# Attention heads in pairs on TensorE: scores that alternate between two heads, three scores banks, eight slots for w

## The edit

TensorE takes the heads two at a time. It makes the scores of heads 2p and 2p+1 in four matmuls that alternate between the two (their rows in `stack` are different strips of 32), then turns the w of the two heads four places back (three before). The values product of a quad moves ahead of the transposes of its step. Scores go round three banks in place of two, w has eight slots in place of four. To free the bank, pv and the turned output share one bank, each a half of it, and the values product that starts a new group of eight heads now also waits for `attn` of the group before. normed2 becomes a view of `squares`. The side work on ScalarE, VectorE and TensorE moves by one head in several places; ScalarE's copy of o_sb now stands ahead of the exponential of its step.

```diff
-        score_bank, turned_bank = bank[0:2], bank[2:4]
-        pv_bank, ot_bank, front_bank, tail_bank = bank[4:8]
+        score_bank, turned_bank = (bank[0], bank[1], bank[4]), bank[2:4]
+        pv_bank, ot_bank = bank[5][:, 0:S], bank[5][:, S:2 * S]
+        front_bank, tail_bank = bank[6:8]
...
-        w = sb("w", [P, ZR, QT, S])
+        WR = 8
+        w = sb("w", [P, WR, QT, S])
...
-        normed2 = sb("normed2", [P, GT, D])
+        normed2 = squares[:, :].rearrange("p (t d) -> p t d", t=GT)
...
-        CLOSING = 3
+        CLOSING = 4
+        SB = len(score_bank)
+        HP = H // 2
...
+        def pairs(engine, pair_step):
+
+            for p in range(HP):
+                pair_step(0, p, True, False, True)
+            with engine.Fori(1, B - 1) as b:
+                for p in range(HP):
+                    pair_step(b, p, True, True, True)
...
# VectorE, head_step
-                            z[:, h % ZR, qt, :], score_bank[h % 2][:, qt * S:(qt + 1) * S],
+                            z[:, h % ZR, qt, :], score_bank[h % SB][:, qt * S:(qt + 1) * S],
...
-                if (prev and h == 6) or (own and h == 14):
+                if (prev and h == 7) or (own and h == 15):
...
-                if nxt and h == 7:
+                if nxt and h == 6:
                     make_h_t(b + 1)
...
# ScalarE, head_step
+                if (prev and h == 4) or (own and h == 12):
+                    pair = b * PAIRS + (h - 4) // 8 - 1
+                    act.wait_ge(s_pv, 2 * (pair + 1))
+                    at_least(act, s_oT, pair)
+                    act.activation(o_sb[:, :], pv_bank[:, :], ACT.Copy).then_inc(s_o, 1)
...
# TensorE
+            def score_pair(b, p):
+
+                n, g = b * H + 2 * p, p // 2
+                if p % 2 == 0:
+                    if g < QUADS - 1:
+                        pe.wait_ge(s_rep, (QUADS - 1) * b + g + 1)
+                    else:
+                        pe.wait_ge(s_rep_last, b + 1)
+                at_least(pe, s_z, n if p == 0 else n - 1)
+                for qt in range(QT):
+                    for h in (2 * p, 2 * p + 1):
+                        part = stack[32 * (h % HT):32 * (h % HT + 1), g, :, :]
+                        last = pe.matmul(score_bank[h % SB][:, qt * S:(qt + 1) * S],
                                          part[:, 0, qt * P:(qt + 1) * P], part[:, 1, :], start=True, stop=True)
+                        if qt == QT - 1:
+                            last.then_inc(s_score, 1)
+
+            def turn_pair(b, p):
+
+                for h in (2 * p, 2 * p + 1):
+                    m = b * H + h - CLOSING
+                    slot = (h - CLOSING) % WR
                     pe.wait_ge(s_w_sub, m + 1)
                     at_least(pe, s_p, m - 1)
...
+            def weigh_values(b, p):
+
+                quad, octet = b * QUADS + (p - 4) // 2, b * PAIRS + (p - 4) // 4
+                g = ((p - 4) // 2) % QUADS
+                pe.wait_ge(s_p, HT * (quad + 1))
+                if g % 2 == 0:
+                    at_least(pe, s_o, octet)
+                    at_least(pe, s_at, octet)
...
+            def pair_step(b, p, own, prev, nxt):
+
+                if own:
+                    score_pair(b, p)
+                if (prev and p in (0, 2)) or (own and p in (4, 6)):
+                    weigh_values(b, p)
+                if (own and p >= 2) or (prev and p < 2):
+                    turn_pair(b, p)
+                for h in (2 * p, 2 * p + 1):
+                    rest_of_head(b, h, own, prev, nxt)
...
-            batches(pe, head_step)
+            pairs(pe, pair_step)
```

More of the change, by code:

```diff
@@ L306, in batches @@
                 head_step(B, h, False, True, False)
+        def pairs(engine, pair_step):
[4 more added lines that the diff above has]
+                    pair_step(b, p, True, True, True)
+            for p in range(HP):
+                pair_step(B - 1, p, True, True, False)
+            for p in range(CLOSING // 2):
+                pair_step(B, p, False, True, False)
         N1 = E * HC
@@ L437, in head_step @@
                 n = b * H + h
-                ready, turned = counted(pool, n + 1), counted(pool, n - ZR + 1)
+                ready, turned = counted(pool, n + 1), counted(pool, n - WR + 1)
                 pool.wait_ge(s_consts, 2)
@@ L443, in head_step @@
                 for qt in range(QT):
-                    sub = pool.tensor_scalar(w[:, h % ZR, qt, :], z[:, h % ZR, qt, :], -1.0,
+                    sub = pool.tensor_scalar(w[:, h % WR, qt, :], z[:, h % ZR, qt, :], -1.0,
                                              z_max[:, h % ZR, qt:qt + 1], ALU.mult, ALU.add)
@@ L670, in head_step @@
                     last.then_inc(s_z, 1)
-                if (prev and h == 6) or (own and h == 14):
-                    pair = b * PAIRS + (h - 6) // 8 - 1
-                    m = PAIRS - 1 if h == 6 else 0
-                    turned = ot_bank[:, 0:S].rearrange("p (t j c) -> p t j c", t=QT, j=HT)
+                if (prev and h == 7) or (own and h == 15):
+                    pair = b * PAIRS + (h - 7) // 8 - 1
+                    m = PAIRS - 1 if h == 7 else 0
+                    turned = ot_bank[:, :].rearrange("p (t j c) -> p t j c", t=QT, j=HT)
                     dve.wait_ge(s_oT, pair + 1)
@@ L678, in head_step @@
                     dve.wait_ge(s_rc, pair + 1)
-                    if h == 14:
+                    if h == 15:
                         at_least(dve, s_aT_ps, b)
@@ L764, in head_step @@
                         front_mean_var(0)
-                    if h == 6:
+                    if h == 8:
+                        dve.wait_ge(s_sq, B * (HC + 1))
                         front_normed(0)
@@ L770, in head_step @@
                     if h == 10:
-                        dve.wait_ge(s_sq, B * (HC + 1))
                         front_h2(0)
@@ L887, in head_step @@
             def head_step(b, h, own, prev, nxt):
[L888 to L892, removed]
+                if own and h in (0, 2):
+                    evacuate_stack(b, 1 + h // 2)
+                if (prev and h == 4) or (own and h == 12):
[3 more added lines that the diff above has]
+                    act.activation(o_sb[:, :], pv_bank[:, :], ACT.Copy).then_inc(s_o, 1)
+                if (own and h >= 4) or (prev and h < 4):
+                    n = b * H + h - 4
+                    slot = (h - 4) % PR
                     act.wait_ge(s_t, n + 1)
                     if slot % HT == 0:
-                        at_least(act, s_pv, b * QUADS + (h - 3) // HT - 1)
+                        at_least(act, s_pv, b * QUADS + (h - 4) // HT - 1)
                     act.activation(probs[:, slot, :, :],
-                                   turned_bank[(h - 3) % 2][:, :].rearrange("p (k q) -> p k q", k=QT),
+                                   turned_bank[h % 2][:, :].rearrange("p (k q) -> p k q", k=QT),
                                    ACT.Exp, scale=-1.0).then_inc(s_p, 1)
[L900 to L904, removed]
                 if own and h in (5, 6):
@@ L923, in head_step @@
                                    ACT.Copy).then_inc(s_w2h, 1)
-                if prev and h == 8:
+                if prev and h == 9:
                     act.wait_ge(s_aT_ps, b)
@@ L928, in head_step @@
                                    bias=cols[:, C_BV:C_BV + 1]).then_inc(s_aT, 1)
-                if prev and h == 10:
+                if prev and h == 11:
                     act.wait_ge(s_y, b)
@@ L944, in head_step @@
                         front_hi(0)
-                if not own and h == 2:
+                if not own and h == 3:
                     act.activation(silu_first[:, :], cols[:, 0:1], ACT.Silu)
@@ L1078, in front_mask @@
                 last.then_inc(s_mask_ps, 1)
[L1080 to L1093, removed]
-                                         part[:, 0, qt * P:(qt + 1) * P], part[:, 1, :], start=True, stop=True)
[L1095 to L1099, removed]
+            def score_pair(b, p):
[10 more added lines that the diff above has]
+                        last = pe.matmul(score_bank[h % SB][:, qt * S:(qt + 1) * S],
+                                         part[:, 0, qt * P:(qt + 1) * P], part[:, 1, :], start=True, stop=True)
+                        if qt == QT - 1:
[4 more added lines that the diff above has]
+                    slot = (h - CLOSING) % WR
                     pe.wait_ge(s_w_sub, m + 1)
@@ L1104, in head_step @@
                             at = kt * S + qt * P
-                            last = turn(turned_bank[(h - 3) % 2][:, at:at + P],
-                                        w[:, slot, qt, kt * P:(kt + 1) * P])
+                            last = turn(turned_bank[h % 2][:, at:at + P], w[:, slot, qt, kt * P:(kt + 1) * P])
                     last.then_inc(s_t, 1)
[L1108 to L1122, removed]
@@ L1123, in head_step @@
-                if (prev and h == 5) or (own and h == 13):
-                    pair = b * PAIRS + (h - 5) // 8 - 1
```

(26 more changed lines are left out.)

## What the kernel has to compute

```python
h = _layernorm(x, axis=-1) * (1 + ca) + sa
# attention
scores = jnp.einsum('bhqd,bhkd->bhqk', Q, K) / math.sqrt(D_K)
scores = scores + _rel_bias_matrix(rel_bias, S)[None]
attn = jax.nn.softmax(scores, axis=-1)
out = jnp.einsum('bhqk,bhkd->bhqd', attn, V)
...
x = x + ga * _L0_attn_ref(h, ...)
h = _layernorm(x, axis=-1) * (1 + cb) + sb
# feed-forward: for each expert i of 8
h = xm @ W1.T + b1[i]
h = h * jax.nn.sigmoid(h)
out = out + mask * (h @ W2.T + b2[i])
...
x = x + gb * _L0_ffn_ref(h, ...)
```

## Baseline

| | us |
|---|---|
| median of 3 runs (lowest, highest) | 414.91 (411.15, 415.88) |
| span of the profiled execution | 411.7 |
| TensorE matmuls busy | 400.0 |
| TensorE weight loads busy (beside the matmuls) | 297.0 |
| VectorE busy | 330.7 |
| ScalarE busy | 306.8 |
| GpSimd busy | 191.9 |

### One profiled run, no edit

How to read it: one execution, slowest core, us unless ns; L and a number is a source line. 1 busy time by engine, 2 the same in 40 slices (tenths; PEclk the granted TensorE clock), 3 DMA queues, 4 the chain that set the end, 5 groups by cost and what they waited for, 6 DMA issues and landing times.

```text
span 411.7 us, 9018 instructions
## 1 busy us (share of the span) xinstructions
PE 400.0 (97%) x2401; PEld 297.0 (72%) x2401; DVE 330.7 (80%) x1117; ACT 306.8 (75%) x557; POOL 191.9 (47%) x330
## 2 busy tenths in 40 slices
PE   8799999999999999999999999999999999999993
PEld 7566666766766766766667878787878878788882
DVE  4747778787887877877976798889898988988884
ACT  2347586776858677685768978898889878888883
POOL 5546677677767768676850122122212221221224
PEclk9758999999999999999999999999999999999998
DMA  8910111101111110111004000320002200131000
GB/s 243 336 53 1 54 53 51 51 14 37 51 51 51 51 41 10 51 51 53 0 2 175 33 0 2 103 103 27 0 1 104 102 25 0 37 144 53 0 0 26
DMA packets 18919, 23.07 MB, mean 56 GB/s; under 512 B 1192, under 2 KB 15536, under 8 KB 17872
## 3 DMA queue, kind: packets, MB, share of 16 engines
q1 hardware_dynamic: 18896, 22.80, 17.0%
HBM read 21.68 MB, written 1.11 MB: 55 GB/s over the span
## 4 chain that ended last, share of the span: by engine, by line
PE 93%; DVE 3%; ACT 2%; issue 1%; POOL 0%; POOLq 0%; DVEq 0%; ACTq 0%
PE bank L1000 24%; PE bank L1196 20%; PE bank L1184 20%; PE bank L1093 14%; PE bank L1118 8%; PE bank L1028 2%; PE bank L1013 2%; DVE normed L593 1%; PE bank L1135 1%; PE bank L1149 1%; PE bank L1070 1%; DVE h_lo L790 0%; DVE h_hi_rest L785 0%; DVE band L815 0%; DVE qk_parts L526 0%
## 5 line engine op out<-in xcount | busy, mean ns | idle before, releaser
L444 POOL TENSOR_SCALAR w<-z,z_max 128x256 f32<-128x256 f32 x256 | 128.7, 514 | 62.2 <-issue 52.6
L666 DVE CUSTOM_DVE_ANT_0 z<-bank,band 128x256 f32<-128x256 f32 x256 | 98.1, 420 | 43.0 <-issue 33.4
L963 ACT ACTIVATE z<-bank,cols,w_scale 128x512 f32<-128x512 f32 x128 | 99.3, 777 | 21.5 <-PE bank L1184 21.1
L897 ACT ACTIVATE probs<-bank 128x512 f32<-128x512 f32 x128 | 76.3, 597 | 50.7 <-PE bank L1000 49.1
L1000 PE MATMUL bank<-ident,w 128*128 128x128 f32 x512 | 86.9, 294 | 0.3 <-ACT probs L897 0.3
L482 POOL TENSOR_TENSOR band<-band 128x512 f32<-128x512 f32 x24 | 32.7, 1364 | 107.8 <-DVE band L815 107.8
L1000 PEld LDWEIGHTS bank<-ident,w 128*128 128x128 f32 x512 | 55.7, 144 | 18.4 <-issue 1.7
L1093 PE MATMUL bank<-stack 32*128 32x256 f32 x256 | 65.7, 336 | 0.8 <-ACT stack L869 0.5
L1093 PEld LDWEIGHTS bank<-stack 32*128 32x128 f32 x256 | 38.9, 189 | 28.3 <-issue 18.6
L790 DVE TENSOR_TENSOR h_lo<-z,qk_parts 128x512 fp32r<-128x512 f32 x64 | 43.7, 690 | 18.0 <-ACT qk_parts L970 17.2
L790 DVE TENSOR_TENSOR h_lo<-z,h_hi_rest 128x512 fp32r<-128x512 f32 x64 | 55.8, 906 | 2.2 <-ACT h_hi_rest L970 1.5
(11 more groups left out here) (134 smaller groups left out, 598.2 us busy)
## 6 DMA issues: line engine op xcount, KB each, us to landing
probs<-mask_rows SPq DMA_DIRECT2D x8, 1024.0 KB, 4.7
w_raw<-in_w_v_dram SPq DMA_DIRECT2D x16, 256.0 KB, 2.9
band<-in_rel_ext_dram SPq DMA_DIRECT2D x4, 768.0 KB, 8.2
w_t<-in_w_in_hid_dram SPq DMA_DIRECT2D x8, 256.0 KB, 2.7
w_t<-in_w_hid_out_dram SPq DMA_DIRECT2D x8, 256.0 KB, 3.1
x_sb<-in_x_dram SPq DMA_DIRECT2D x1, 896.0 KB, 6.5
out_dram<-x_sb SPq DMA_DIRECT2D x3, 256.0 KB, 2.3
wmod_sb<-in_wmod_dram SPq DMA_DIRECT2D x1, 384.0 KB, 3.6
```

Source lines behind the costliest of these rows:

```text
L444: sub = pool.tensor_scalar(w[:, h % ZR, qt, :], z[:, h % ZR, qt, :], -1.0, z_max[:, h % ZR, qt:qt + 1], ALU.mult, ALU.add)
L666: last = dve.tensor_tensor_reduce(z[:, h % ZR, qt, :], score_bank[h % 2][:, qt * S:(qt + 1) * S], band[:, h, last_key:last_key + S][:, ::- ...
L897: act.activation(probs[:, slot, :, :], turned_bank[(h - 3) % 2][:, :].rearrange("p (k q) -> p k q", k=QT), ACT.Exp, scale=-1.0).then_inc(s ...
L963: act.activation(hidden[:, t % HR, :], bank[t % 2][:, :], ACT.Silu, bias=cols[:, C_B1 + t:C_B1 + t + 1], scale=w_scale[:, e, t % HC:t % HC ...
```

## Measured

New time over old: 0.9722, so faster.

The kernel after takes 402.66 us (median of 5 runs, 400.28 to 403.37) against 413.38 us of the kernel before in the same comparison (5 runs, 411.15 to 415.88): a ratio of 0.9722, 95% interval 0.9673 to 0.9771, or about 11 us less.

A forecast was written before the change was run, and what follows sets the result against it. The prediction took TensorE to bound the attention stage. Pairing heads gains 28 us; waits for attn cost some 8 us, VectorE and lumps another 6, net 14 us saved: 401 us, range 391 to 413.

The forecast's parts named there:

- TensorE bounds the stage: Attention stage: TensorE, busy for all 25.00 us of the stretch, sets the time until another engine takes over.
- The gain of a pair: Scores of two heads on TensorE: 0.75 us in place of 1.18, 0.43 us per pair, 28 us over 64 pairs.
- the block with its entry: Scores of a pair on TensorE: 0.17 us of entry plus 0.45 to 0.75 us, taken as 0.75 in all.
- The entry into the 32-row form: TensorE between transposes and scores: a drain of 0.17 us each time, 0.59 us less about 0.42; once per pair.
- The wait for attn: First quad's values product on TensorE waits for VectorE's attn: 0.6 us, half where a batch opens; some 8 us in all.
- The 14 us put on all waits: Cost set against the gain in attention: some 8 us for attn and another 6 us for VectorE and lumps.
- in lumps: Pairs deliver work to VectorE unevenly; with VectorE at 80%, leaving 5 us per 25, another 6 us of cost.
- The way to the other side: Scores matmuls on two row strips don't overlap: only the drain is saved, 11 us, waits take 14; 418 us.
- Faster by over 1%: Outcome for the whole kernel's time, chance 0.74; within 1% had 0.15 and slower 0.11.

## Looking back

### Why the prediction was right in its outcome, and where its sum was off

The prediction was 401 us, with a range of 391 to 413 us and faster as the likely outcome; 402.66 us was measured. The main cause of the measured outcome: the scores of two heads now cost one block on TensorE, and a block of four matmuls takes the 0.43 us of a block of two, because matmuls whose rows lie on two strips of 32 run at once. With the saved entry into such blocks that is worth 4.5 us a batch where nothing waits, and waits for attn and for probs, 2.5 us a batch together, with some smaller ones, leave 1.47 us of it (24.40 to 22.93 us a batch).

- **TensorE bounds the stage, so time off its stream comes off the end.** This held for the kernel before, which had TensorE busy for all of a 25 us stretch. It held only in part for the gain: after the change TensorE idles 4.06 of 25 us.
- **The gain of a pair, taken as 0.43 us, 28 us in all, was sized too small.** Measured is 0.56 us (two heads from 2.02 to 1.46 us), 36 us over 64 pairs as an estimate. With both heads of a pair put on one strip the block took 0.67 us; so the overlap of strips is 0.24 us of the 0.56. The other 0.32 come from sharing one block (0.17 us) and from one way from transposes to scores in place of two (0.15 us). The range that the prediction gave for the block with its entry, 0.62 to 0.92 us, was too high: it is 0.43 us plus an entry.
- **The entry into the 32-row form, read as 0.17 us of drain, was misread.** In the kernel before four transposes needed 0.49 us until another full-width operation began (102.96 to 103.45 us in the trace), not 0.42, and 0.59 until scores began: the entry is 0.10 us. In the trace 0.42 us is the busy time of their weight loads, not the distance between starts.
- **The wait for attn was foreseen, with half its size.** The prediction put attn 2.5 us after the scores and TensorE there after 1.9 us, a wait of 0.6 us. Attn ended 2.7 us after them (its reciprocal and multiplies take 0.64 us, not the 0.56 of the prediction), TensorE arrived after 1.68 us since its scores were cheaper than assumed, and 0.25 us more passed between the end of attn and the product: 1.25 us.
- **The wait for probs was missed; this is the step that failed.** Before, the product of a quad stood behind the transposes of its step; the change puts it ahead of them, and ScalarE's exponential of the quad's last head stands behind two splits of 1.27 us. The prediction looked at VectorE alone. With the splits moved behind that exponential alone, the wait of 1.25 us was gone, a batch took 22.41 us and the kernel 399.14 us.
- **The 14 us put on all waits** (8 for attn, 6 for VectorE and for pairs that deliver work "in lumps") compare with about 3 us a batch (4.5 less 1.47), as an estimate 24 us in all, of which attn and probs are 10 us each. The two errors, 8 us too little gain and 10 us too little cost, nearly cancel. That the time came close is luck in part; the sum was not right in its terms.
- **The way to the other side, 418 us if strips don't overlap,** does not hold either: with both heads on one strip the kernel took 408.44 us, still below the 415.07 us of the kernel before beside it. Sharing a block pays without any overlap.
- **Chances.** Faster by over 1% had 0.74, and it came. The waits do not add up one by one, which the prediction's sum took them to do. With the product put back behind the transposes, both waits before it went and a batch fell by only 0.23 us of 2.5, since TensorE then waited 1.2 us for exponentials ahead of the transposes and 0.7 us for v_wide. With two scores banks and no wait for attn a batch took 23.06 us, as waits for z came instead.

### What to carry to other kernels

In this kernel scores matmuls with a contraction of 32 rows are best issued in blocks whose heads lie on different strips: the second head then rides in the time of the first (0.43 us for four, against 0.67 us on one strip). Before such a step is priced, ask of each other engine where the last result that the step needs stands in its own order: here an exponential behind 1.27 us of side work cost as much as the shared bank. A wait that is removed on the tightest engine need not be paid out in full; here 0.52 us of 1.25 came through in one case and 0.23 of 2.5 in another.

### What the runs showed of the hardware

Two scores matmuls on two strips start almost together: in one block of the kernel after, the records start at 115.876 and 115.880 us, and the next two at 116.099 and 116.103 us. The Trainium skill, page "TensorE: Matmul & The Clock Gate", section "The mechanism", says that matmuls on different row groups of the array start about 4 ns apart; the trace agrees, with 3 or 4 ns in 63 of 64 blocks.

Not expected was that the order of writing made no difference. With both matmuls of one head written ahead of both of the other, the block still took 0.43 us and two matmuls started within 6 or 7 ns, though two on one strip start 0.22 us apart in the kernel before. The scores semaphore shows why: it is raised by the second and the fourth matmul as written, but by the third and the fourth to start, in all 64 blocks. So the third matmul as written started ahead of the second, which lay on a strip in use. The same section of the Trainium skill says that matmuls start and end strictly in program order; the order of writing is not the one that this trace shows. That the gap of the first two is 6 or 7 ns in 63 of 64 blocks, and 3 or 4 ns when written in alternation, speaks for the engine having passed over the second one; that the program was put in another order before it ran is not ruled out by any run.

With all four on one strip of rows, the starts in one block are 91.945, 92.168, 92.286 and 92.403 us: the second comes 0.22 us after the first, and each further one 0.12 us after the one before. So a longer block costs less for each matmul, and two blocks of two made into one save 0.17 us without any overlap of strips (2 x 0.42 less 0.67 us).
